# Routing weights laid over the experts' rows by broadcast DMAs, context turned by 32x32 blocks in the last two attentions, and a new order of work

### What does this kernel compute?

```python
# first layer
x = x + tanh(g_xattn[0]) * xattn(layernorm(x), ctx_768, ...)   # 16 heads of 8, 77 keys
for c in range(6):                                             # node c, 8 heads of 16, 512 keys
    q = ew[c, 0] * (nodes[c - 1] @ We[eq] + be[eq])
    k, v = ...                                                 # the same from earlier nodes
    nodes[c] = act_w[c] * mha(q, k, v, Wq[c], Wk[c], Wv[c], Wo[c]) + q
x = x + tanh(g_ffn[0]) * layernorm(nodes[5])
# second layer
x = x + tanh(g_xattn[1]) * xattn(layernorm(x), ctx_768, ...)
h = layernorm(x)
scores = sigmoid(h @ w_router)                                 # 64 experts in 8 groups
topk_w, topk_idx = ...                                         # 4 groups, then 8 experts a token
topk_w = 2.5 * topk_w / (sum(topk_w) + 1e-20)
y = sum over chosen e of topk_w[e] * (silu(h @ we_gate[e]) * (h @ we_up[e])) @ we_down[e]
x = x + tanh(g_ffn[1]) * (y + shared expert)
```

### What does the change do?

- Experts: the routing weights stay one float32 array. TensorE turns it after block 7 instead of block 11, ScalarE copies it, SyncE stores it to HBM (64 x 128, 32 KB) and eight DMAs read it back, each 8 rows (4 KB) into each of 64 partitions, 256 KB. `spread`, its selection matrix (1 MB load) and the float16 split on VectorE go; VectorE multiplies with the array in SBUF.
- Context of node 5 and of the second cross attention (`TURNED`): instead of copy, TensorE transpose, reciprocal and product, second transpose and copy, VectorE turns 32x32 blocks, normalizes and turns them back, and the output projection takes two matmuls with rows of Wo rearranged to match. Node 5's value bias becomes a matmul in `fa`.
- `schedule()` gets new durations, new landing times, new priorities and a new share of evacuations between ScalarE and VectorE; eight `st` steps of the first cross attention move to VectorE, thirteen of its sixteen score steps (eight before) take ScalarE's form.
- Small late loads share their SBUF with the buffers of the bias preparation, so they wait for it.

```diff
-ROUTED_AT = 11
+ROUTED_AT = 7
...
 BY_DVE = [
...
+    ('prep', 2), ('qx', 'F', 1, 1, 0), ('qx', 'F', 5, 0, 0), ('st', 'X', 0, 0, 1, 0), ('st', 'X', 0, 0, 2, 0), ('st', 'X', 0, 1, 1, 0),
+    ('st', 'X', 0, 1, 3, 0), ('st', 'X', 0, 2, 2, 0), ('st', 'X', 0, 2, 3, 0), ('st', 'X', 0, 3, 0, 0), ('st', 'X', 0, 3, 3, 0), ('vb', 2),
+    ('xT', 'F', 0), ('xT', 'F', 1), ('xT', 'F', 2), ('xT', 'F', 3), ('xq', 0, 0), ('xq', 0, 1), ('xq', 0, 2), ('xq', 0, 3), ('xq', 1, 0),
...
-X_BY_ACT = [(0, 0, 0), (0, 0, 1), (0, 0, 3), (0, 1, 0), (0, 1, 2), (0, 2, 1), (0, 3, 0), (0, 3, 1), (1, 0, 0), (1, 0, 1)]
+X_BY_ACT = [(0, 0, 0), (0, 0, 2), (0, 0, 3), (0, 1, 0), (0, 1, 1), (0, 2, 0), (0, 2, 1), (0, 2, 2), (0, 2, 3), (0, 3, 0), (0, 3, 1), (0, 3, 2), (0, 3, 3), (1, 0, 0), (1, 0, 1)]
+TURNED = [('F', 5, 0), ('X', 1, 0)]
...
+        if (kind, c, t) in TURNED:
+            work['otn', kind, c, t] = [('DVE', 1.45, 1.50)]
+            return
...
-        work['load_f', c] = [('SP', .9, .9), dma(1.25, 2.9)]
+        work['load_f', c] = [('SP', .9, .9), dma(1.25, 4.6)]
...
-          ('load_f', 0): 6.7, ('load_sel', 'K'): 6.7, ('load_sel', 'Q'): 6.7, ('load_sel', 'R'): 6.7, ('prep', 0): 12.0, ('prepb', 0): 12.0, ('xv', 1): 12.0, ('kb', 'X', 1, -1): 12.0}
+          ('load_f', 0): 6.7, ('load_sel', 'K'): 6.7, ('load_sel', 'Q'): 6.7, ('load_sel', 'R'): 6.7, ('bz',): 8.6, ('prep', 0): 14.5, ('prepb', 0): 14.5, ('xv', 1): 17.0, ('kb', 'X', 1, -1): 17.0}
...
+        TOT, TON = (KRS[:, 256 * n:256 * n + 256] for n in range(2))
+        CTH = KX[:, 0:256].rearrange("p (a t) -> p a t", a=2)
...
+        WP, WT = NODE[:, 1, 0:NE], NODE[0:NE, 1, NE:NE + P]
+        WB = SA[:, NPAIR * P:2 * NPAIR * P].rearrange("p (e t) -> p e t", e=NPAIR)
...
+                    if ('X', L, t) in TURNED:
+                        W('context_ready', ('otn', 'X', L, t))
+                        for a in range(2):
+                            last = pe.matmul(bank[:, 0:P], CTH[:, a, :], XWO1[:, a, :], start=(a == 0), stop=(a == 1))
+                        last.then_inc(sems[written(s_)], 1)
...
                 elif k == 'fin':
                     bank = BANK[in_bank['fa',][0]]
-                    ct = ('ctxT', 'F', NN - 1, 0)
-                    W(read(ct), ct)
-                    pe.matmul(bank[:, 0:P], CTXT[nth[ct] % 2][:], WO[:, NN - 1, :], start=False, stop=True).then_inc(sems['fin_written'], 1)
+                    W('context_ready', ('otn', 'F', NN - 1, 0))
+                    for a in range(2):
+                        last = pe.matmul(bank[:, 0:P], CTH[:, a, :], WO5[:, a, :], start=False, stop=(a == 1))
+                    last.then_inc(sems['fin_written'], 1)
...
+                    W(read(biases(NN - 1)), biases(NN - 1))
+                    pe.matmul(bank[:, 0:P], BM[:, 3 * NN - 1:3 * NN].broadcast_to([P, P]), WO(NN - 1), start=False, stop=False)
...
-            def spread(q):
-
-                if q >= 2:
-                    pe.wait_ge(sems['ht_done'], q - 1)
-                for r in range(4):
-                    last = pe.matmul(BANK[q % 2][:, P * r:P * r + P], SELE[:, 4 * q + r, :], WT, start=(r == 0), stop=True, skip_group_check=True)
-                last.then_inc(sems['wb_written'], 1)
...
                     if i == ROUTED_AT:
                         pe.wait_ge(sems['w_ready'], 1)
-                        pe.transpose(BANK[1][:, :].bitcast(f16)[:, 0:P], WP.rearrange("p a e -> p (a e)"), IDH[:]).then_inc(sems['wt_written'], 1)
-                    elif i == ROUTED_AT + 2:
-                        pe.wait_ge(sems['wt_copied'], 1)
-                        pe.wait_ge(sems['load_sel_e'], 16)
-                        spread(0)
-                    elif i == ROUTED_AT + 3:
-                        spread(1)
+                        pe.transpose(BANK[1][0:NE, 0:P], WP, IDENT[:]).then_inc(sems['wt_written'], 1)
                 pe.wait_ge(sems['h_done'], 1)
                 pe.matmul(OT[:, 0:P], HS[1][0:FE, 0:P], WSD[:], start=True, stop=False)
                 for q in range(NCHUNK - 1):
-                    if q + 2 < NCHUNK - 1:
-                        spread(q + 2)
                     down(q)
...
+                elif k == 'st':
+                    W('st_written', s_)
+                    if pt_nth[s_] >= NPT:
+                        W('pv_done', pv_of(pt_order[pt_nth[s_] - NPT]))
+                    dve.tensor_copy(pt(s_)[0:SK, :, :], bank[0:SK, :].rearrange("p (a t) -> p a t", a=4)).then_inc(sems['x_moved'], 1)
...
+                elif k == 'otn':
+                    _, kind, c, t = s_
+                    H, d = HEADS[kind], DH[kind]
+                    W('pv_done', last_pv(kind, c, t))
+                    link(dve.transpose(TOT, BANK[in_bank['pv', kind, c, t, 0][0]][:, 0:2 * P]))
+                    o, to = (a.rearrange("p (h e) -> p h e", h=H) for a in (TOT, TON))
+                    link(dve.reciprocal(REC[0][:, 0:H], o[:, :, d]))
+                    link(dve.tensor_tensor(to, o, REC[0][:, 0:H].unsqueeze(2).broadcast_to([P, H, 2 * P // H]), ALU.mult))
+                    dve.transpose(CTH, TON).then_inc(sems['context_ready'], 1)
...
-                dve.tensor_scalar(WP[:, 0, :], CHOSEN, 2.5, SMALL[:, 2:3], ALU.mult, ALU.mult).then_inc(sems['dve_step'], 1)
-                done[0] += 1
-                link(dve.tensor_scalar(TAILS, CHOSEN, 2.5, SMALL[:, 2:3], ALU.mult, ALU.mult))
-                link(dve.tensor_tensor(TAILS, TAILS, WP[:, 0, :], ALU.subtract))
-                dve.tensor_scalar(WP[:, 1, :], TAILS, SHIFT, None, ALU.mult).then_inc(sems['w_ready'], 1)
+                dve.tensor_scalar(WP.rearrange("p (a e) -> p e a", a=2), CHOSEN.rearrange("p (e a) -> p e a", a=2), 2.5, SMALL[:, 2:3], ALU.mult, ALU.mult).then_inc(sems['w_ready'], 1)
                 for q in range(2, NCHUNK - 2):
                     gated(q)
                 for q in range(NCHUNK - 1):
                     if q < 2:
                         gated(NCHUNK - 2 + q)
-                    dve.wait_ge(sems['wb_written'], q + 1)
+                    if q % 2 == 0:
+                        dve.wait_ge(sems['wb_in%d' % (q // 2)], 32)
                     dve.wait_ge(sems['h_done'], q + 2)
-                    h = SA[:, 512 * q:512 * q + 512]
-                    dve.tensor_tensor(h, h, BANK[q % 2][:], ALU.mult).then_inc(sems['ht_done'], 1)
+                    h = SA[:, 512 * q:512 * q + 512].rearrange("p (e t) -> p e t", e=4)
+                    dve.tensor_tensor(h, h, WB[:, 4 * q:4 * q + 4, :], ALU.mult).then_inc(sems['ht_done'], 1)
...
+                    sp.wait_ge(sems['wt_copied'], 1)
+                    sp.dma_start(wd, WT).then_inc(sems['wt_out'], 16)
+                    sp.wait_ge(sems['wt_out'], 16)
+                    for n in range(4):
+                        for a in range(2):
+                            sp.dma_start(WB[FE * a:FE * a + FE, 8 * n:8 * n + 8, :], wd[NPAIR * a + 8 * n:NPAIR * a + 8 * n + 8, :].unsqueeze(0).broadcast_to([FE, 8, P])).then_inc(sems['wb_in%d' % n], 16)
```

More of the change, by code:

```diff
@@ L83, in max_heads, with context_of @@
     return (GM * g, GM) if (c, t) in HALVES else (0, 2 * GM)
+def context_of(*unit):
+    return ('otn' if unit in TURNED else 'ctxT',) + unit
 def query_step(kind, c, t):
@@ L191, in spread_by @@
 def spread_by(step, n):
-    return ('DVE', 0.00058 * n + 0.16, 0.00058 * n + 0.24) if step in BY_DVE else ('ACT', 0.00098 * n + 0.11, 0.00098 * n + 0.21)
+    return ('DVE', 0.00058 * n + 0.21, 0.00058 * n + 0.28) if step in BY_DVE else ('ACT', 0.00098 * n + 0.11, 0.00098 * n + 0.21)
 def pool(*ops):
@@ L218, in attention @@
                 work['s', kind, c, t, g] = [pe_rows(), dve(308), act(77, True, 4)] if (c, t, g) in X_BY_ACT else [pe_rows(), ('DVE', .90, .96), ('ACT', .37, .46)]
-                work['st', kind, c, t, g, 0] = [pe(1070), act(512)]
+                work['st', kind, c, t, g, 0] = [pe(1070), by(('st', kind, c, t, g, 0), 512)]
         else:
@@ L224, in attention @@
                 n = max_heads(c, t, g)[1]
-                work['mp', kind, c, t, g], work['mT', kind, c, t, g] = [dve(0, 0) if c else dve(4 * n, 0, 0)], [pe(134), spread_by(('mT', kind, c, t, g), P * n)]
+                work['mp', kind, c, t, g], work['mT', kind, c, t, g] = [('DVE', .55, .50) if c else ('DVE', .78, .72)], [pe(134), spread_by(('mT', kind, c, t, g), P * n)]
             for g in range(2):
@@ L234, in norm @@
     def norm(tag, t):
-        work['ls', tag, t], work['ln', tag, t], work['xT', tag, t] = [('DVE', .61, .73), ('Pool', .63, .63)], [('DVE', .26, .28)], [pe(260), by(('xT', tag, t), 128)]
+        work['ls', tag, t], work['ln', tag, t], work['xT', tag, t] = [('DVE', .61, .73), ('Pool', .63, .63)], [('DVE', .30, .30)], [pe(260), by(('xT', tag, t), 128)]
     for L in (0, 1):
@@ L276, in all_steps @@
         work['load_moe', j] = [('SP', .45, .45), dma(.7, 2.9)]
-    work['load_small',], work['load_sel_e',] = [('SP', 3.2, 3.2), dma(2.5, 3.5)], [('SP', .45, .45), dma(2.7, 4.5)]
```

(122 more changed lines are left out.)

24 lines of the change are left out of this document (8 added, 16 removed), and 111 rows, old and new, of tables (BY_DVE, LIFT).

### What did one profiled run look like?

The page is one execution under the profiler, slowest core; times in us unless marked ns, Lnnn a source line. Parts: engine busy times, 40 slices in busy tenths (PEclk is TensorE's granted clock), DMA queues, the critical chain, the costliest instruction groups (busy, mean ns, idle before and its releaser), DMA issues. The chain is left out here.

```text
span 237.5 us, 7481 instructions; the slowest of 8 cores (232.8 to 237.5 us)
## 1 busy us (share of the span) xinstructions
PE 218.2 (92%) x2822; PEld 175.5 (74%) x2822; DVE 161.7 (68%) x419; ACT 132.3 (56%) x293; POOL 60.8 (26%) x107
## 2 busy tenths in 40 slices
PE   6909999999999998999989999999999889989996
PEld 5608788787888775676568765777787777779995
DVE  4712779798989659999933698998759044256472
ACT  3314798245876862973788447849576505343300
POOL 6510406984602460630510680000000020000000
PEclk9999999999999999999999999999999999999999
DMA  6799800544769567459459457700340000000000
GB/s 97 122 170 343 278 7 6 135 97 116 208 150 284 128 196 178 131 170 218 112 138 238 103 182 177 239 0 3 110 163 0 3 3 0 3 0 3 0 1 14
DMA packets 24979, 26.86 MB, mean 113 GB/s; under 512 B 13248, under 2 KB 19136, under 8 KB 24320
## 3 DMA queue, kind: packets, MB, share of 16 engines
q1 hardware_dynamic: 24832, 26.25, 42.1%
q10 hardware_dynamic: 112, 0.13, 0.2%
HBM read 20.02 MB, written 6.36 MB: 111 GB/s over the span
## 5 line engine op out<-in xcount | busy, mean ns | idle before, releaser
L1283 ACT ACTIVATE pt<-bank 128x512 f32<-128x512 f32 x112 | 57.3, 616 | 6.4 <-PE bank L1016 6.0
L1508 DVE TENSOR_REDUCE nm<-bank 128x1 f32<-128x512 f32 x88 | 55.5, 682 | 4.3 <-PE bank L990 4.1
L1016 PE MATMUL bank<-qaf,kaf 112*128 112x128 bf16 x480 | 33.5, 219 | 0.3
L1016 PEld LDWEIGHTS bank<-qaf,kaf 112*128 112x128 bf16 x480 | 28.4, 98 | 5.2 <-issue 1.7
L1034 PE MATMUL bank<-pt,vf 128*32 128x128 f32 x896 | 30.4, 276 | 0.2 <-DVE nm L1508 0.2
L1034 PEld LDWEIGHTS bank<-pt,vf 128*32 128x32 f32 x896 | 22.7, 109 | 4.8 <-ACT pt L1283 1.5
L990 PE MATMUL bank<-kaf,qaf 96*128 96x512 bf16 x88 | 24.6, 380 | 0.5 <-issue 0.4
L1675 POOL TENSOR_TENSOR rstd<-ve,neghalf 128x1 f32<-128x1 f32 x11 | 6.1, 557 | 72.3 <-DVE ve L1337 58.2
L890 PE MATMUL bank<-q_consts 128*128 128x128 f32 x130 | 21.1, 293 | 0.6 <-DVE nm L1508 0.4
L1511 DVE TENSOR_REDUCE ft<-bank 128x4 f32<-128x512 f32 x32 | 20.3, 680 | 0.9 <-PE bank L996 0.8
L890 PEld LDWEIGHTS bank<-q_consts 128*128 128x128 f32 x130 | 17.6, 200 | 2.5 <-issue 1.0
(11 more groups left out here) (193 smaller groups left out, 409.6 us busy)
## 6 DMA issues: line engine op xcount, KB each, us to landing
kaf<-k_parts SPq DMA_DIRECT2D x5, 768.0 KB, 7.2
edge<-in_f_edges SPq DMA_DIRECT2D x6, 384.0 KB, 12.3
wg<-in_moe_gate SPq DMA_DIRECT2D x8, 256.0 KB, 5.7
wu<-in_moe_up SPq DMA_DIRECT2D x8, 256.0 KB, 6.9
edge<-in_moe_down SPq DMA_DIRECT2D x8, 256.0 KB, 5.1
qaf<-q_parts SPq DMA_DIRECT2D x10, 192.0 KB, 3.0
k_parts<-kp SPq DMA_DIRECT2D x5, 384.0 KB, 3.2
k_parts<-kp SPq DMA_DIRECT2D x5, 256.0 KB, 3.6
```

Source lines behind the costliest of these rows:

```text
L1016: last = pe.matmul(bank[:, P * r:P * r + P], kk[0:KROWS, h, P * kt:P * kt + P], q[0:KROWS, h, :], start=True, stop=True)
L1283: act.activation(pt(s_)[:, :, :], bank[:, :].rearrange("p (a t) -> p a t", a=4), ACT.Exp, scale=float(DH[kind]) ** -0.5).then_inc(sems['ex ...
L1508: dve.tensor_reduce(m[:, h:h + 1], bank[:], AX.X, ALU.max, negate=True).then_inc(sems[read(s_)], 1)
```

### What were the times without the change?

| what | value |
|---|---|
| median of 3 runs | 238.77 us |
| fastest run | 238.41 us |
| profiled execution, its time / span of its slowest core | 239.29 us / 237.5 us |
| spans of the 8 cores | 232.8 to 237.5 us |
| granted TensorE clock, slowest core | 1.00 in every stretch |
| busy, whole span: PE / DVE / ACT / POOL | 218.2 / 161.7 / 132.3 / 60.8 us |
| busy from 14 to 18 us: PE / DVE / ACT | 0.64 / 0.00 / 0.00 us of 4 |
| busy from 40 to 80 us: PE / DVE / ACT | 38.80 / 34.37 / 24.36 us of 40 |
| busy from 209.7 to 225.8 us: PE / DVE / ACT | 16.10 / 9.25 / 6.72 us of 16.1 |
| VectorE product with a 128x512 bank in the experts, mean | 0.69 us |
| 256-wide copy of a context bank on ScalarE (L1292), mean | 0.38 us |
| loads of 256 KB of expert weights, median from issue to landing | 5.1 to 6.9 us |
| stores of 32 KB of query parts, median from issue to landing | 1.7 us |
| highest rate in a fortieth of the span | 343 GB/s |

### What happened to the run time?

New time over old: 1.0179, so slower.

The changed kernel took 242.37 us in the median of four runs (242.03 to 243.00), beside 238.79 us of the kernel before in the same rounds. The ratio is 1.0179, 95% interval 1.0156 to 1.0201: slower by 3.6 us, where 232.9 us was predicted. Runs over 1.5% above a kernel's fastest, or with one half of the chip longer at a lower clock, are left out of the ratios and their intervals and kept in the medians (of the kernel before 1 of 4 here, 16 of 31 beside the first four experiments, 5 of 17 beside the last two), so a ratio isn't the quotient of its medians.

The account below looks back on a forecast made before the run. TensorE, busy 218 of 237.5 us, was taken to bound the kernel; 238.8 - 3.0 (start) - 1.1 (context) - 1.75 (experts) = 232.9 us, range 229.3 to 237.2.

Parts of the forecast that it names:

- closing a wait at the start: Start, first node's weights: of TensorE's 5.5 us wait behind a load, only about 3 us counted as recovered.
- Context: Before the output projection: four VectorE operations and one more matmul replace 2.25 us; 0.55 us saved, twice, 1.1 us.
- Experts: Between the down products, after 209.7 us: eight weight spreads of 0.22 us go away, 1.75 us saved, no wait expected.
- the way of the weights through HBM: In the experts: 32 KB store, 1.7 us, to 218.4; eight 256 KB broadcasts, first in near 223, last near 227.
- The rival named in the prediction: Broadcasts collide, TensorE waits 5 us in down products; extra VectorE evacuations eat the gain; near 242 us; slower 0.05.

Follow-up runs that it names:

- the first four experiments: Changed kernel with node 5's gap filled, 1.0096, with both gaps filled, 1.0101; kernel before with the experts' part alone, 0.9961, without node 5's fillers, 1.0064.
- the last two: Changed kernel again, unaltered, ratio 1.0137; changed kernel with the old order, banks, fillers and evacuation share put back, ratio 0.9976.

### Why was the prediction wrong?

**The main cause of the measured outcome is the new order of work.** The change had three parts: the routing weights by broadcast DMAs, the context of two attentions turned on VectorE, and a new order. With the first two kept, but each engine's order, banks, fillers and share of evacuations put back, the kernel took 236.69 us, where the whole change took 241.66 us and the kernel before 238.56 us in the same rounds (ratios to before 0.9976 and 1.0137, intervals 0.9934 to 1.0018 and 1.0097 to 1.0177).

**The step that failed: that closing a wait at the start shortens the kernel.** The prediction took 3 us off the time for the 5.5 us in which TensorE had stood at the first node's weights, and left out the other 2.5 us for a late load and VectorE's extra evacuations. It put at nothing what TensorE's own work becomes behind that point. (The 5.5 us were of the slowest core; the mean of the eight was 2.9 us.) Node 0's first scores indeed came 3.0 us earlier (43.5 instead of 46.5 us, mean of the cores). But the wait was not filled with work that had to be done anyway: up to that point TensorE had done about 36.5 us of useful matmuls before (46.5 less 6.7 idle and 3.3 of fillers) and 34.1 us after (43.5 less 3.8 and 5.6). The new plan holds fillers where the old one held work: 40 matmul records of fillers up to there instead of 18. Lines of the fillers, core 0, from 9 us to the first scores (count, busy us, mean ns, idle before), before the change:

```profile
L890 PE MATMUL bank<-q_consts 128*128 128x128 f32 x12 | 2.6, 318 | 0.0
```

and after it:

```profile
L909 PE MATMUL bank<-q_consts 128*128 128x128 f32 x34 | 5.3, 294 | 0.0
```

So the first milestone moved by 3.0 us, but about 2.4 us of work moved behind it. The next stages paid it back and more: from node 0's first scores to node 5's last ones 137.6 us instead of 131.8 us.

The later runs compare the orders with all else equal: with the whole change node 5's last scores started at 181.6 us, with the old order put back at 178.2 us. The idle time up to there was nearly the same, 11.6 and 11.5 us. The new order saved 2.1 us of it before node 0's first scores and lost 2.0 us in the stage right behind them. About 1.6 of the 3.4 us are fillers (58 matmul records of them instead of 38), and the other 1.6 us are longer busy time of the rest. At most 0.9 us of that can come from the clock, as 1.7 us a core were spent at half of it (2.1 us with the old order, 1.7 of them before 23 us). What remains isn't attributed. Which entry of the new plan (priorities, durations, the share of evacuations) does it was not tried.

**Stops in the middle.** In four of the eight cores of the changed kernel TensorE stood 1.6 to 2.9 us near 156 us at a score matmul whose inputs were there. Core 3, from its timeline:

```profile
158.52 0.38 PE L1015 MATMUL bank<-kaf,qaf 96*128 96x512 bf16 x1 [2.90 <-issue]
```

The stage in which they lie took 99.0 to 101.5 us in these cores and 97.2 to 97.7 us in the other four, beside 93.9 to 94.5 us before. So of the 4.9 us by which its mean grew (94.1 to 99.0 us), about 1.6 us go with the stops and 3.3 us came without them. Such stops, over 1.2 us between 140 and 165 us, were in 10 of 32 cores in the four profiles with the new order and in 4 of 32 in the four with the old one. Neither the forecast nor its rival had them, and no run took them away.

**A wait that the prediction didn't look for.** In the new order the scores of node 0's second tile stand before their queries have come back from HBM: TensorE idles 0.8 to 2.5 us there. With eight filler matmuls in this gap and seven at node 5, the half-clock stretches fell to 0.7 a core from 1.2 to 1.5, but node 5's last scores still started at 181.1 us; filling an idle gap doesn't remove it.

**Context: right in kind, smaller, and with a price.** Predicted were 1.5 us for four VectorE operations and 1.1 us saved over the two places. The operations measured 1.52 us. With the old order the stage of node 5 shortened from 10.5 to 10.0 us, the following one, with the cross attention's context in it, from 18.5 to 18.3 us in cores at full clock: 0.7 us in all. What the prediction missed is that fillers stood before the removed transposes. TensorE now idles 1.75 us at node 5, and in six of eight cores the granted clock then fell from 1.0 to 0.5 (2.4 to 1.2 GHz) for 3.4 us, which made the following stage 19.4 us: 1.1 us lost in each, more than the 0.7 us. With seven fillers in the gap no core had it. The Trainium skill ("TensorE: Matmul & The Clock Gate", section "HAM oscillation — how this bites in real kernels") puts the cost of time at the lower clock at half of that time. That would be an estimate of 1.7 us for 3.4 us; the rows show 1.1 us. Part of the stretch is fillers and waits, which may be why; that is argued.

**Experts: right, a little too large.** Predicted were 1.75 us saved and no wait. With this part alone in the kernel before, the stage took 24.1 instead of 25.5 us, 1.4 us saved, and the whole kernel's ratio was 0.9961 (0.9909 to 1.0014). The mis-sized term is the way of the weights through HBM. The prediction had the last broadcast in 8.6 us after the store (218.4 to 227 us); with this part alone it took 11.7 to 13.2 us, 4.7 to 5.5 us of them between SyncE's first and last issue. In the changed kernel the 32 KB store before them, counted at 1.7 us, took 1.8 us in four cores and 3.5 to 3.8 us in the other four. The blocks then wait for their weights in several cores. In the slowest core the first block waited 2.6 us, and the clock halved behind that wait, so that its stage took 27.7 us, 2.2 us more than before. On the store, the Trainium skill ("DMA: Bandwidth & Descriptors", section "Anatomy of one DMA — SWDGE (gpsimd) path") gives DMAs that GpSimd issues a fixed cost of about 2 us, most of it the receipt of the write. This store was issued by SyncE; its 1.8 us in four cores come near that figure, the other four took up to twice it, and no run shows what the time was spent on.

**The rival named in the prediction** joined broadcasts so late that TensorE waits 5 us with a new order that eats the start's gain through VectorE's extra evacuations (8 x 0.69 us), for 242 us. That the time is the same is in part luck. Only its second half is the cause: alone, the broadcasts are a gain, and the longest wait for them was 2.6 us. Nor is its mechanism shown: VectorE's operations up to node 5's last scores add up to 152.2 us instead of 150.8 us, 1.4 us more and not 5.5.

**The slowest of eight cores counts.** The mean over the cores grew by 1.6 us (232.8 to 234.4 us at the last addition), the slowest one's span by 2.9 us. In four runs of the changed kernel, cores with no half-clock stretch spanned 233.1 us in the mean, those with three 240.0 us. A stretch follows a wait, so this includes the waits. Another 0.4 us of the difference lies outside of the spans (time less slowest span, 2.1 to 2.2 us, before 1.8 us). It goes with the new order too: 2.1 to 2.2 us in the five later runs of the changed kernel, 1.7 to 1.9 us in the eleven with the old order put back. What fills it stays open.

### What carries over to other kernels?

A wait near the start is worth only the useful work that can be moved into it: compare busy time less fillers up to the next milestone, not the time of the milestone. A change that is made of local improvements and a new plan should be measured in these two parts: here the improvements alone gave 0.2% by the ratio (0.9976, 0.9934 to 1.0018), and the plan lost 1.6%. And where a matmul is taken out of a serial chain, see whether fillers stood before it that kept TensorE's clock up.

### What did the runs show of the hardware?

An idle stretch of 1.75 us of TensorE at node 5, with busy time on both sides, was followed by 3.4 us at half clock in six of eight cores of the changed kernel, and in three of eight with the old order put back; gaps of 0.8 to 2.5 us at the queries' read were followed by such a stretch in five of eight, and one of 2.1 us in the kernel before too (core 4, at 22 us, the clock at half from 25 us). With the gap at node 5 filled the stretch there came in none of eight. For one core the same gap may or may not bring it; the kernel's time is that of the slowest core.

At the stops of 1.6 to 2.9 us near 156 us in four cores of the changed kernel, the profile calls TensorE's wait issue. The DMA queues of core 3 in the microsecond from 155 us (packets, MB, share of 16 engines):

```profile
q1 hardware_dynamic: 138, 0.24, 63.5%
q8 instruction: 1, 0.02, 5.8%
```

In each of the four, a 16 KB packet of this instruction queue ended 1.5 to 1.7 us before TensorE went on, behind six loads of 256 KB issued from 145 us; in the other ten such stops of the profiled runs a packet like it ended 1.3 to 2.1 us before. That the engine waited for its instructions fits, but it is argued from these times only and was not tried.
